# Cross attention on fp32 operands, 32 partitions per head, with self-attention outputs moved inside SBUF

## The edit

- Cross attention no longer splits into bf16 parts. The query and key weights are laid out on the host with 32 columns per head (16 of the head, one row of ones, one row for the negated maximum, 14 of zeros), so the projections give fp32 queries and keys with one head per 32 partitions. They stay in SBUF.
- The pass for the maxima takes two heads at once, on 64 partitions, against keys laid out in two blocks (`k2`, built by GpSimd). The scores of a head use 18 rows of its own 32 partitions, and the values 77 rows and 32 columns.
- Cross attention goes by chunk, and TensorE's, VectorE's and ScalarE's programs interleave the maxima of one chunk with the attention of an earlier one and the output projections of self-attention and of cross attention.
- The outputs of both attentions go from SBUF to SBUF, by a DMA per head.
- The loads of `sw1` and `sw2`, weights of the shared expert, are issued by ScalarE earlier. Adding a block to the residual rotates over two PSUM banks instead of four.

The core of the diff:

```diff
...
+            def give_output(s, n, c):
+                b, g = divmod(n, NG)
+                at = CPB * b + c
                 sync.wait_ge(s.o_ready, CPB * (n + 1) + (c + 1))
-                sync.sem_inc(sync_turn, 1)
-                dst = dst_d[bass.ds(n, 1), :, c * CH:(c + 1) * CH].rearrange("o r t -> (o r) t")
-                sync.dma_start(dst, o_nrm[:, c, :]).then_inc(s.o_stored[c], 16)
+                for h in range(GH):
+                    r0 = GH * HD * (g % 2) + HD * h
+                    dst = feat_a[r0:r0 + HD, g // 2, at * CH:(at + 1) * CH]
+                    sync.dma_start(dst, o_nrm[32 * h:32 * h + HD, c, :]).then_inc(s.o_stored[c], 16)
...
-            def stack_context():
-                sync.wait_ge(ctx_step, 13)
-                for m in range(KD):
-                    for b in range(B):
-                        g0 = NG * b + 2 * m
-                        src = xk_parts[:, :, (B * m + b) * SKV:(B * m + b + 1) * SKV]
-                        sync.dma_start(xk_parts_d[:, g0:g0 + 2, :, :].rearrange("s g r t -> (g r) s t"), src).then_inc(xk_stored, 16)
-                sync.wait_ge(xk_stored, 16 * KD * B)
-                sync.wait_ge(ones_rows, 2)
-                for r, part in enumerate(KEY_PARTS):
-                    src = xk_parts_d[part].rearrange("n (d h) t -> d n (h t)", d=HD)
-                    sync.dma_start(xk_all[r * HD:(r + 1) * HD, :, :], src).then_inc(xk_in, 16)
...
+            def store_cross_tops(n):
+                sync.wait_ge(cs.tops_taken, n + 1)
+                for h in range(GH):
+                    dst = xq[32 * h + TOP_ROW:32 * h + TOP_ROW + 1, n, :, :].rearrange("o g (i t) -> o (g i) t", t=P)
+                    sync.dma_start(dst, xtop_T[NG * TPC * h:NG * TPC * (h + 1), n, :]).then_inc(cs.top_rows_in[n], 16)
+            def give_cross_output(n):
+                sync.wait_ge(n1.out_ready, TPC * (n + 1))
+                for g in range(NG):
+                    sync.wait_ge(cs.o_ready, NG * n + g + 1)
+                    for h in range(GH):
+                        r0 = GH * HD * (g % 2) + HD * h
+                        dst = feat_a[r0:r0 + HD, g // 2, n * CH:(n + 1) * CH]
+                        sync.dma_start(dst, xo_nrm[32 * h:32 * h + HD, g, :]).then_inc(oxT_in[n], 16)
...
-            for n in range(NCH):
-                for m in range(KD):
-                    store_parts(N_ITEMS + KD * n + m, n, m, xq_parts_d, m)
-                if n % CPB == CPB - 1:
-                    wait_stored(N_ITEMS + KD * (n + 1))
-                    b = n // CPB
-                    for r, part in enumerate(QUERY_PARTS):
-                        src = xq_parts_d[part, NG * b:NG * (b + 1)].rearrange("g (d h) t -> d g (h t)", d=HD)
-                        sync.dma_start(xq_all[r * HD:(r + 1) * HD, NG * b:NG * (b + 1), :], src).then_inc(xq_in[b], 16)
...
+            def block_keys():
+                pool.wait_ge(ctx_step, 9)
+                pool.memset(k2, 0.0).then_inc(k2_step, 1)
+                for h in range(GH):
+                    pool.wait_ge(k2_step, h + 1)
+                    pool.tensor_copy(k2[32 * h:32 * h + 32, :, :, h % 2, :], xk[32 * h:32 * h + 32]).then_inc(k2_step, 1)
+                pool.wait_ge(k2_step, 1 + GH)
...
+            def take_queries(n):
+                for g in range(NG):
+                    act.wait_ge(cs.projected, NG * n + g + 1)
+                    act.activation(xq[:, n, g, :], PS[:, 6 + g % 2, :], ACT.Identity, bias=bq_s[:, g:g + 1]).then_inc(cs.queries_taken, 1)
+            def take_cross_tops(n):
+                act.wait_ge(cs.tops_turned, n + 1)
+                act.activation(xtop_T[0:GH * NG * TPC, n, :], PS[0:GH * NG * TPC, 7, 0:P], ACT.Copy).then_inc(cs.tops_taken, 1)
+            def cross_exponentials(n):
+                for g in range(NG):
+                    e = NG * n + g
+                    if e >= 2:
+                        act.wait_ge(cs.values_done, e - 1)
+                    for hp in range(2):
+                        act.wait_ge(cs.scores_ready, 2 * e + hp + 1)
+                        act.activation(xprobs[0:SKV, e % 2, 2 * hp:2 * hp + 2, :], PS[0:SKV, 2 + 2 * hp:4 + 2 * hp, :],
+                                       ACT.Exp, scale=SCALE).then_inc(cs.exp_done, 1)
...
+            norm(n1, 0)
+            norm(n1, 1)
+            take_turned(n1, 0)
+            take_queries(0)
+            take_turned(n1, 1)
+            take_queries(1)
+            for c in range(CPB):
+                act.wait_ge(ss.o_stored[c], S_OUT * (NN + 1))
+            for dst, src in ((sw1_s, sw1), (sw2_s, sw2)):
+                act.dma_start(dst, src.rearrange("(k p) n -> p k n", p=P)).then_inc(shared_w_in, 16)
+            take_cross_tops(0)
+            norm(n1, 2)
+            take_turned(n1, 2)
+            take_queries(2)
+            take_cross_tops(1)
+            cross_exponentials(0)
+            norm(n1, 3)
+            take_turned(n1, 3)
+            take_queries(3)
+            take_cross_tops(2)
+            cross_exponentials(1)
+            take_cross_tops(3)
+            cross_exponentials(2)
+            norm(n2, 0)
+            take_turned(n2, 0)
+            cross_exponentials(3)
...
+            def project_queries(n):
+                for g in range(NG):
+                    if NG * n + g >= 2:
+                        pe.wait_ge(cs.queries_taken, NG * n + g - 1)
                     for k in range(KD):
-                        mm = pe.matmul(PS[:, 6 + m, :], wq_s[:, k, m * P:(m + 1) * P], feat_b[:, k, n * CH:(n + 1) * CH],
+                        mm = pe.matmul(PS[:, 6 + g % 2, :], wq_s[:, k, g * P:(g + 1) * P], feat_b[:, k, n * CH:(n + 1) * CH],
                                        start=(k == 0), stop=(k == KD - 1))
-                    mm.then_inc(projected, 1)
-            pe.wait_ge(n1.added, NT)
-            pe.wait_ge(whole_ready, N_ITEMS + KD * NCH)
-            pe.wait_ge(xk_in, 16 * (len(KEY_PARTS) + 1 + 3 * B))
-            rows_ = CROSS.max_rows
-            for b in range(B):
-                pe.wait_ge(xq_in[b], 16 * (len(QUERY_PARTS) + (0 if b else 1)))
+                    mm.then_inc(cs.projected, 1)
...
+            def cross_units(n):
+                b = n // CPB
                 for g in range(NG):
-                    for u in range(QT // XB):
-                        pe.wait_ge(cs.unit_taken, QT // XB * g + (QT // XB * NG * b + u + 1))
-                        for i in range(XB * u, XB * (u + 1)):
-                            for h in range(GH):
-                                queries = xq_all[0:rows_, bass.ds(g + NG * b, 1), h * S + i * P:h * S + (i + 1) * P]
-                                keys = xk_all[0:rows_, bass.ds(g + NG * b, 1), h * SKV:(h + 1) * SKV]
-                                mm = pe.matmul(PS[:, i % (2 * XB), h * SKV:(h + 1) * SKV],
-                                               queries.rearrange("p o t -> p (o t)"), keys.rearrange("p o t -> p (o t)"),
+                    pe.wait_ge(cs.queries_taken, NG * n + g + 1)
+                    for v in range(2):
+                        unit = 2 * (NG * n + g) + v
+                        if unit >= 2:
+                            pe.wait_ge(cs.unit_taken, unit - 1)
+                        for u in range(2):
+                            i = 2 * v + u
+                            for hp in range(2):
+                                out_ = PS[:, 2 + 2 * v + hp, 0:4 * SKV].rearrange("p (h u w) -> p h u w", h=2, u=2)[:, :, u, :]
+                                mm = pe.matmul(out_, xq[64 * hp:64 * hp + 64, n, g, i * P:(i + 1) * P], k2[64 * hp:64 * hp + 64, g, b, :, :],
                                                start=True, stop=True)
                         mm.then_inc(cs.unit_ready, 1)
-                pe.wait_ge(cs.tops_ready, b + 1)
-                pe.transpose(PS[:, 6 + b, 0:P], ntop[:], idf[:]).then_inc(xtops_turned, 1)
-            attention(CROSS, cs, xprobs)
-            for n in range(AHEAD):
-                out_projection(n2, n, wxo_s, oxT_in)
-            pe.wait_ge(cs.o_taken, len(CROSS.value_banks) + CPB * NN)
-            for n in range(NCH):
-                turn(n2, n)
-                if n + AHEAD < NCH:
-                    out_projection(n2, n + AHEAD, wxo_s, oxT_in)
+            def turn_cross_tops(n):
+                pe.wait_ge(cs.unit_taken, 2 * NG * (n + 1))
+                pe.transpose(PS[0:GH * NG * TPC, 7, 0:P], xtop[:, n, :, :, :].rearrange("p h g i -> p (h g i)"),
+                             idf[:]).then_inc(cs.tops_turned, 1)
+            def cross_scores(n, g):
+                e, b = NG * n + g, n // CPB
+                for hp in range(2):
+                    if e:
+                        pe.wait_ge(cs.exp_done, 2 * e + hp - 1)
+                    for h in (2 * hp, 2 * hp + 1):
+                        mm = pe.matmul(PS[0:SKV, 2 + h, :], xk[32 * h:32 * h + XROWS, g, b, :], xq[32 * h:32 * h + XROWS, n, g, :],
```

(209 more changed lines are left out.)

377 lines of the change are left out of this document (154 added, 223 removed).

## The computation

```python
x = layernorm(x + self_attention(x))             # causal, queries scaled by a gate per head and position
x = layernorm(x + cross_attention(x, ctx, mask))
x = layernorm(x + mixture_of_experts(x))         # one shared and 16 routed experts, top 2

# cross_attention
qm, km, vm = split_heads(q @ Wq.T + bq), split_heads(k @ Wk.T + bk), split_heads(v @ Wv.T + bv)
scores = einsum('bnlh,bnph->bnlp', qm, km) / sqrt(16)        # 16 heads, 1024 queries, 77 keys
scores = where(mask, scores, -1e8)
out = einsum('bnlp,bnph->bnlh', softmax(scores), vm) @ Wo.T + bo
```

## Baseline

| | |
|---|---|
| time, median of 3 runs | 869.03 us (864.8 to 873.45) |
| profiled execution, its time | 866.84 us |
| profiled execution, its span | 864.7 us |
| TensorE busy, matmuls | 732.6 us (85%) |
| VectorE busy | 481.1 us (56%) |
| ScalarE busy | 297.4 us (34%) |
| GpSimd busy | 181.5 us (21%) |
| chain that ended last, by engine | PE 64%, DVE 14%, DMA 10%, issue 7% |

### Its profile

How to read it: one execution, slowest core, us unless ns; L and a number is a source line. 1 busy time by engine, 2 the same in 40 slices (tenths; PEclk the granted TensorE clock), 3 DMA queues, 4 the chain that set the end, 5 groups by cost and what they waited for, 6 DMA issues and landing times.

```text
span 864.7 us, 12776 instructions
## 1 busy us (share of the span) xinstructions
PE 732.6 (85%) x3738; PEld 388.3 (45%) x3771; DVE 481.1 (56%) x1000; ACT 297.4 (34%) x462; POOL 181.5 (21%) x213
## 2 busy tenths in 40 slices
PE   5977699999899999662348978899999999989995
PEld 2633233343333333331232266565556666655563
DVE  2657698899789843662345585421133333332556
ACT  2532245656565567230007812011022222211221
POOL 5422021122113121422201200571000000017500
PEclk9989599999999999795557996999999999999998
DMA  9465545524533232387931469921022222213301
GB/s 265 148 146 153 120 93 125 114 66 103 115 78 81 66 89 55 101 127 134 119 33 54 140 209 350 337 106 38 0 74 86 89 87 90 86 60 104 103 24 49
DMA packets 89039, 95.45 MB, mean 110 GB/s; under 512 B 34740, under 2 KB 76545, under 8 KB 86660
## 3 DMA queue, kind: packets, MB, share of 16 engines
q1 hardware_dynamic: 81149, 82.72, 38.0%
q0 software_dynamic: 3072, 8.39, 3.0%
q10 hardware_dynamic: 4776, 3.82, 1.9%
HBM read 57.70 MB, written 36.81 MB: 109 GB/s over the span
## 4 chain that ended last, share of the span: by engine, by line
PE 64%; DVE 14%; DMA 10%; issue 7%; ACT 2%; POOL 1%; SPq 1%; DVEq 0%; another core or an unknown queue 0%; PEld 0%; ACTq 0%; POOLq 0%; PEldq 0%
PE PS L1166 12%; PE PS L1208 9%; PE PS L973 7%; DVE tops L1347 7%; PE PS L960 6%; PE PS L1176 6%; PE PS L1227 5%; PE PS L909 5%; DMA region_r<-xq_parts_d 3%; DMA xq_parts_d<-region_m 3%; PE PS L927 3%; PE PS L1061 2%; DVE region_s L1413 1%; PE PS L1198 1%; DMA o_cross_d<-region_s 1%
## 5 line engine op out<-in xcount | busy, mean ns | idle before, releaser
L795 ACT ACTIVATE region_r<-PS 128x1024 f32<-128x1024 f32 (+3 forms) x224 | 175.9, 839 | 107.2 <-PE PS L960 106.4
L1347 DVE TENSOR_REDUCE tops<-PS 128x1 f32<-128x512 f32 (+3 forms) x304 | 180.8, 650 | 26.1 <-PE PS L913 14.2
L909 PE MATMUL PS<-region_r 96*128 96x128 bf16 (+3 forms) x576 | 111.4, 284 | 14.0 <-DVE tops L1347 12.4
L1166 PE MATMUL PS<-feat_b,region_s 128*128 128x512 f32 (+1 forms) x256 | 118.3, 608 | 0.8 <-DVE region_m L1673 0.8
L973 PE MATMUL PS<-region_r 128*32 128x512 f32 (+3 forms) x896 | 99.4, 517 | 7.6 <-DVE region_s L1413 6.3
L960 PE MATMUL PS<-region_r 128*128 128x512 bf16 (+3 forms) x374 | 86.8, 327 | 7.0 <-DMA region_r<-region_r 4.6
L1208 PE MATMUL PS<-region_r,region_m 128*128 x188 | 88.7, 594 | 0.5 <-ACT region_m L857 0.4
L909 PEld LDWEIGHTS PS<-region_r 96*128 96x128 bf16 x576 | 44.6, 100 | 97.5 <-DVE tops L1347 78.6
L667 POOL TENSOR_SCALAR_AFFINE_SELECT region_r<-region_r 128x512 f32<-128x512 f32 x64 | 40.6, 634 | 181.6 <-ACT region_r L795 181.6
L1621 DVE TENSOR_TENSOR region_w<-region_m,PS 128x512 f32<-128x512 f32 x32 | 21.9, 688 | 99.8 <-PE PS L1166 99.8
L1166 PEld LDWEIGHTS PS<-feat_b,region_s 128*128 128x128 f32 x256 | 50.1, 197 | 51.9 <-issue 50.4
(11 more groups left out here) (141 smaller groups left out, 818.4 us busy)
## 6 DMA issues: line engine op xcount, KB each, us to landing
region_r<-in_rw_dram SPq DMA_DIRECT2D x12, 1024.0 KB, 12.1
slots_x_d<-ntop SPq DMA_DIRECT2D x8, 768.0 KB, 4.6
region_r<-xq_parts_d SPq DMA_DIRECT2D x12, 512.0 KB, 17.7
region_m<-slots_x_d SPq DMA_DIRECT2D x47, 128.0 KB, 2.0
slots_y_d<-region_m SPq DMA_DIRECT2D x47, 128.0 KB, 1.7
o_self_d<-region_s SPq DMA_DIRECT2D x16, 256.0 KB, 2.0
o_cross_d<-region_s SPq DMA_DIRECT2D x16, 256.0 KB, 2.0
q_parts_d<-region_m SPq DMA_DIRECT2D x8, 384.0 KB, 2.5
```

What stands on the lines that cost most here:

```text
L795: act.activation(probs[0:A.keys, st % A.slots, 2 * hp:2 * hp + 2, q0:CH], PS[0:A.keys, 2 + 2 * hp:4 + 2 * hp, q0:CH], ACT.Exp, scale=SCALE ...
L909: mm = pe.matmul(bank[:, a * w:(a + 1) * w], q_st[0:A.max_rows, p, h0 + a, i * P:(i + 1) * P], k_st[0:A.max_rows, p, h0 + a, k0:k0 + w], s ...
L1166: mm = pe.matmul(PS[:, 2 * (h % 2) + w, :], ws[:, k, h * P:(h + 1) * P], feat_b[:, k, bass.ds(n * CH, CH)], start=(k == 0), stop=(k == KD ...
L1347: v.tensor_reduce(tops[:, h0:h0 + nh, i, kc], PS[:, banks[k % len(banks)], 0:nh * w].rearrange("p (a w) -> p a w", a=nh), AX.X, ALU.max).t ...
```

## On the chip

The kernel now needs 4.6% more time.

The changed kernel takes 908.84 us (median of 4 runs, 906.14 to 912.15) and the kernel before 868.99 us (864.8 to 873.45): 1.046 times the time, 95% interval 1.0394 to 1.0525. It is slower by 40 us, where 848 us was forecast. The profiled execution spans 908.6 us against 864.7.

The account below looks back on a forecast made before the run. No engine was taken to bound the stage; its phases mostly follow each other on in-order TensorE. Maxima 26, exponentials 33, projections 29, rest 60 and 25 gave 173 us, 14 less, plus some 7 us elsewhere: 848 us, range 825 to 875.

Parts of the forecast that it names:

- 173 us: Last value matmul of self-attention to router's logits: the forecast sum of the stage, 14 us less than 187.5 us.
- The trips through DRAM go: Chain before cross attention: 20.4 us storing query parts and 29.8 us loading stacks both go, replaced by work in line.
- Query projections, 29 us: Query projection: doubles from 16 matmuls to 32 at 0.90 us each, 29 us instead of 14.
- Maxima, 26 us paced by VectorE: Cross attention's maxima: keep 32 reductions of 0.80 us, 26 us, paced by VectorE.
- Exponentials, 33 us paced by ScalarE: Cross attention's exponentials: 32 of 1.02 us, 33 us, paced by ScalarE, with score matmuls assumed to stay behind it.
- The rest, 85 us: Output projections, transposes, norms, handovers: 60 us interleaved, 25 us for the last two chunks' projection, norm and router.
- Seven us beside the stage, from a lighter start of self-attention and earlier loads of weights: Outside the stage: earlier shared-expert weight loads and a lighter self-attention start give some 7 us more, an estimate.
- The risk that was named, score matmuls on row strips one after another: Cross-attention scores: if row strips run one by one, 64 at 0.90 us take 58 us, ending near 888 us.
- the forecast had 14: Last value matmul of self-attention to router's logits: the stage was to get 14 us shorter, to 173 us.

## Looking back

### Why the prediction was wrong

The forecast was 848 us (825 to 875), faster by 21; the kernel came out 40 us slower, at 908.84 us. Nearly all of the miss lies in one stage, from the last take of self-attention's values to the read of the router's logits. The forecast gave it 173 us instead of 187.5; it took 227.4.

The main cause is the clock of TensorE, for which the forecast had no term: it priced every matmul at its time at full clock. The change raises TensorE's busy time in this stage to 182 of 227 us, from 117 of 188, but in many phases with waits of 0.4 to 3.3 us at their handovers, and its granted clock stands at half for a large part of that work (mean 0.71). With 158 bf16 matmuls on the full array put into those waits, work that nothing uses, the time fell from 907.55 to 875.44 us on the same chip and the stage's clock rose to 0.95. On that chip the change had cost 39 us, and these runs put 32 of them down to the clock. Padding the matmuls with zero rows alone (scores to 32 rows, values to 128) took the stage's clock to 0.82 and the time to 899.64 us, on a chip where the kernel before took 864.07. By the trace, TensorE's busy time beyond what the same work would need at full clock (estimated as busy time times granted clock) rose from 21 to 57 us in the stage; the kernel before had the half clock too, but more than half of it while TensorE stood idle.

- **The trips through DRAM go, right.** The waits of 20.4 and 29.8 us for stored and loaded parts are gone from the chain. But TensorE's idle time in the stage fell by 25 us only, from 70.7 to 45.5, since waits on VectorE and ScalarE took its place: 19.1 us ahead of the transposes for VectorE's normalising alone, where it was 8.8 before.
- **Query projections, 29 us: the size was right at full clock only.** They took 36.1 us, and 28.5 us with the waits filled by those matmuls. The price of 0.90 us a matmul was read in a stretch at full clock.
- **Maxima, 26 us paced by VectorE: right in size.** The reductions took 24.2 us.
- **Exponentials, 33 us paced by ScalarE: this step failed.** It assumed that the score matmuls stay hidden behind ScalarE. Instead ScalarE waited 21.2 us for scores, and the four attention phases (one per chunk of 512 queries, from the first score to the last value matmul) took 71.5 us. Of the 38.5 us of this miss about 18 are the clock: with the waits filled and the matmuls padded to 32 and 128 rows, the phases took 53.9 us. The other 21 us I put down to the start and the end of a phase, which the forecast left out, and to cutting the attention into four pieces. Each piece begins with a wait for the first exponential, and in three of them for its table (1.2 to 2.4 us), and ends with values that wait for VectorE to empty their bank (0.9 us): 11.4 us in all. In the kernel before, the same 32 exponentials in one piece took 38.6 us from first score to last value. What the cutting costs is read from the traces and was not tested by a run.
- **The rest, 85 us: near enough at full clock.** Projections, maxima and phases taken off, about 84 us are left in the filled and padded kernel (191.6 - 30.2 - 24 - 53.9) and 96 us in the changed one (227.4 - 36.1 - 24.2 - 71.5). The difference I put down to the clock again: TensorE's output projections, transposes and router matmuls took 60.3 us, and 46.4 us in the filled and padded kernel. Sixteen instructions of an output projection took 3.7 us at full clock and up to 6.1 us here.
- **Seven us beside the stage, from a lighter start of self-attention and earlier loads of weights: none came.** The stage starts 4.0 us later than before instead of earlier (in the other profiles of this study 2.1 to 6.9 us later), for a reason that was not tested, and what lies behind the router takes the same 332.1 us in both, though two of the shared expert's weights are loaded earlier.
- **The risk that was named, score matmuls on row strips one after another, fell.** Four fp32 score matmuls on strips of 18 rows take 1.10 us at full clock, where a full one takes 0.90. The forecast gave 888 us for that case, and the time went beyond it all the same, by the clock, which had no place in the list although the stage before already ran at a mean of 0.74.

The one piece of the kernel before, from its first score matmuls to the end of its last value matmuls (start us, us, engine, line):

```profile
457.07 1.91 PE L960 MATMUL PS<-region_r,region_s 128*77 128x512 bf16 x4
494.56 1.07 PE L973 MATMUL PS<-region_r 128*32 128x512 f32 x8 [0.36 <-ACT region_r L795]
```

The Trainium skill's page "TensorEngine Tiling (Array Packing)", section Key Properties, says that tiles work independently and can run their matmuls in parallel; the 1.10 us agree. The Trainium skill's page "TensorE: Matmul & The Clock Gate", section Loop structure matters more than you think, has the loop nest decide whether matmuls run at full clock; in its good example they stay back to back. The filled run agrees, 0.95 against 0.71.

What stays: with the waits filled and the matmuls padded, at a clock of 0.97, the stage takes 191.6 us, no less than the 187.5 of before, and the kernel 872.06 us against 868.13 on that chip. Of the 191.6 us, 9.3 are added matmuls on the chain of waits. Without them the stage would take some 182 us at the least, an estimate that lets no wait come back in their place. So no run shows a gain, and by this estimate the change would have gained some 5 us at most in the stage at that clock, where the forecast had 14. It trades 25 us of idle TensorE for 29.5 us of TensorE work (estimated as busy time weighted with the granted clock, 95.8 to 125.3 us).

### What to carry to other kernels

Where a change moves work from waiting to TensorE, price its matmuls at the granted clock that the new arrangement will have, and not at that of a dense stretch. Read the clock by windows beside the busy share: a stage that is 80% busy at a clock of 0.7 can be slower than one that is 62% busy, and matmuls that nobody needs, put into the waits (158 here), show within one run what the clock costs. Cutting a pipelined stage into pieces pays the start and the end once for each piece: here a wait of 1.2 to 2.4 us and one of 0.9 us in each of four.

### What the runs showed of the hardware

- Behind many waits of 1.2 to 3.3 us the granted clock fell to half and stayed there in the work that followed; with the waits filled it mostly did not (mean 0.95 instead of 0.71). Not every such wait did it: behind 1.8 us ahead of a maxima matmul (385.3 to 387.1 us) it was still 1.00 up to 392.5 us. Query projections on the full array, right behind a transpose that had waited 1.6 us, took 9.4 us instead of 7.1.
- A busy TensorE does not by itself get the clock back. In the first attention phase, with scores on 18 rows a head and values on 77 rows, it was busy for 10 us on end (410 to 420 us), and the clock fell to 0.50 and stayed there. With 32 and 128 rows, the added ones zeros, each of the four phases came back to 1.00 before its end (the first at 420 to 425 us). Padding only the values did nothing. Few rows alone do not decide it either: with the waits filled, three of the four phases on 18 and 77 rows ran at 1.00, and the third fell to 0.50.
